# Loads of x, identity and masks reordered, weight rests moved from VectorE to GpSimd, a bias product moved, warming products dropped between turns, in a two-layer decoder on eight cores

## The chip, the cores and the metric

The kernel runs on the 8 cores of one Trainium2 chip, as two dies of four cores (0 to 3, 4 to 7). Each core computes one of eight batch rows from its own copy of the weights; the cores exchange nothing. The metric is the device time in microseconds of the slowest core. Engines in the rows: PE is TensorE (PEld its weight loads), DVE is VectorE, ACT ScalarE, POOL GpSimd, SPq and ACTq the queues of SyncE and ScalarE that issue transfers.

## What is computed

For x of 100 x 256 per row and a context of 361 x 192, with 16 heads of 16:

```python
x = x + L0_attn(_layernorm(x), w_Q, w_K, w_V)                 # 16 heads, softmax
x = x + L0_xattn(_layernorm(x), ctx, mask, Wq, Wk, Wv, Wo)    # 16 heads over 361 context rows
x = x + L0_ffn(_layernorm(x), ...)                            # shared 512 + 16 experts of 64, gated by top 4 of 16
x = x + L1_attn(_layernorm(x), Wq, bq, Wk, bk, Wv, bv, Wo, bo)  # causal, biases
x = x + L1_xattn(_layernorm(x), ctx, Wq, bq, Wk, bk, Wv, bv)  # one head of 256
x = x + L1_ffn(_layernorm(x), ...)                            # 8 experts of 704, top 2
```

The feed-forward weights are used as fp32 split in two parts: a rounded part and the rest, raw less rounded, so that three products (rounded by high, rest by high, rounded by low) give nearly fp32 results.

## The kernel before

Each engine has its own program, an ordered list of instructions with semaphore waits; the order is written by hand and nothing is rescheduled. What stands behind a waiting instruction on an engine waits with it. Six stages follow each other, each from a layer norm (numbered 0 to 5) to an addition to x.

**Layer norm.** VectorE takes the moments (L657, L659), adds epsilon (L661), subtracts the mean (L664); GpSimd raises the variance to the power -1/2 (`inverse_deviation`, L346); VectorE multiplies (L671); TensorE transposes the two halves with the identity (L1009), and ScalarE and VectorE copy one half each out of PSUM (L447, L681). Layer norm 1 has VectorE's rest of the keys (L692) between the subtraction and the multiplication.

**Start.** SyncE issues x, ctx, wkv0, wq0, wo0, mask and the first chunk of expert weights; ScalarE issues wqkv0, identity, hmask and causal. TensorE runs eight warming products on a zero tile (`keep_warm`, L1004) before it waits for the identity.

**Self-attention** (0 and 1). Four products for queries and keys (L1019), scores by groups of four heads (L1051, in attention 1 with the causal mask by L1050), a softmax by VectorE and ScalarE, transposes of the probabilities (`turn`, L1059) and values (L1066). TensorE takes a list `fill` of what to run between the turns: parts of the cross-attention's keys and warming products in attention 0, warming products in attention 1. Keys of the second half are staged by GpSimd (L357). In attention 1 TensorE then transposes the result (L1312), ScalarE copies it to `attnT` (L631) and TensorE projects it (L1318).

**Cross-attention 0** takes 16 heads through scores, minimum, exponential, three transposes (L1165), values (L1185) and a projection per group of four heads (`x0_project`, L1193, run at heads 13 and 14 and after the loop); reciprocals of the sums are turned by TensorE (L1175) and copied by VectorE (`x0_turned_reciprocal`, L812).

**Feed-forward.** Stage 0 has 3 chunks, stage 1 has 16, eight of them resident before the stage begins. Weights land raw; ScalarE rounds them piece by piece (L457: 6 pieces of 512 columns in stage 0, 3 of 704, 704 and 512 or 768 in stage 1), GpSimd forms the rests (L371) in order of chunk and piece, and VectorE forms some of stage 1's (`weight_rest`, L687): the three of chunk 2, while stage 0 ends, and the first of each of chunks 8 to 15. TensorE waits for the count of rests. Each chunk has gate and up products (L1227 to L1229), a gated hidden tile, transposes (L1257), its rounded part (ScalarE, L562) and rest (VectorE, L946), and down products. SyncE loads stage 1's chunks 0 to 3 when the second addition to x is done.

**Between stage 0's feed-forward and attention 1** TensorE runs `query_keys` (L1295, wqxT by the context keys) and then a product of the query bias with the context keys (L1301), one row in bank 3; ScalarE evacuates the row as `rowX` (L614) and TensorE adds it later to the scores of cross-attention 1 (L1324).

GpSimd's program from cross-attention 0 to attention 1, as one list:

```python
            rests(0, own[0][9:11])
            inverse_deviation(2)
            rests(0, own[0][11:])
            rests(1, own[1][:4])
            inverse_deviation(3)
            rests(1, own[1][4:6])
            stage_keys(1)
```

## Time and profile before

| | |
|---|---|
| time, 3 runs | 157.0, 156.33, 156.88 us; median 156.88 |
| profiled execution | 155.69 us, span 153.9 us on core 6 |
| spans of cores 0 to 7 | 153.5, 152.1, 153.8, 151.0, 153.3, 152.1, 153.9, 151.0 us |
| busy, core 6 | PE 138.3 us (90%), POOL 106.1 (69%), ACT 94.6 (61%), DVE 85.4 (55%) |
| chain that ended last | PE 59%, DMA 21%, DVE 9% |

The span is from a core's first instruction to its last. The chain that ended last is followed back from the last instruction to what released each step. Granted clock is TensorE's, as a share of 2.4 GHz. The profile shows core 6, the slowest; rows of core 7, one of the two fastest, come from the same execution.

### The profile page before, as it was taken

What the parts mean: (1) busy time and instruction counts of PE and PEld (TensorE: products, weight loads), DVE (VectorE), ACT (ScalarE), POOL (GpSimd) and SP (SyncE); (2) the same over time, 40 slices, a digit from 0 to 9 for tenths busy, and PEclk for the clock granted to TensorE, in tenths of its full rate; (3) what the DMA queues carried; (4) which work ended last, traced back from release to release, by engine and by line L of the source; (5) the groups of instructions that cost most, each with busy time, mean ns of one, the idle gap of its engine ahead of it and who ended that gap; (6) DMA issues with size and microseconds to landing.
All of it is one profiled execution on the core that took longest, in us unless ns stands there. A gap on an engine that the chain in (4) does not pass through costs nothing.

```text
span 153.9 us, 2714 instructions; the slowest of 8 cores (151.0 to 153.9 us)
## 1 busy us (share of the span) xinstructions
PE 138.3 (90%) x934; PEld 110.7 (72%) x938; DVE 85.4 (55%) x231; ACT 94.6 (61%) x204; POOL 106.1 (69%) x100
## 2 busy tenths in 40 slices
PE   6199999999997998989999878999999699989992
PEld 2086685856864676856685544799999599979992
DVE  0425728699864646996751625534434489735231
ACT  2112676599997598967866572453554999754230
POOL 1306126699849999809999572999087699999800
PEclk9956999999999999999999999999999999999999
DMA  4896725999951999989300000004699999800000
GB/s 97 234 269 201 299 77 139 318 260 295 313 179 32 332 328 355 353 299 403 156 4 0 0 0 0 4 0 122 227 357 305 322 312 317 298 0 0 0 4 27
DMA packets 6429, 27.84 MB, mean 181 GB/s; under 512 B 1692, under 2 KB 3024, under 8 KB 4496
## 3 DMA queue, kind: packets, MB, share of 16 engines
q1 hardware_dynamic: 5874, 26.77, 52.4%
q10 hardware_dynamic: 542, 0.90, 2.4%
q8 instruction: 8, 0.13, 0.3%
q14 instruction: 5, 0.04, 0.1%
HBM read 26.82 MB, written 0.10 MB: 175 GB/s over the span
## 4 chain that ended last, share of the span: by engine, by line
PE 59%; DMA 21%; DVE 9%; issue 4%; ACT 3%; POOL 0%; ACTq 0%; SPq 0%; DVEq 0%
DMA w_raw<-ffn_in 17%; PE ps L1227 8%; PE ps L1228 7%; PE ps L1229 7%; DMA ident<-ident_in 4%; PE ps L1051 4%; PE ps L1019 4%; PE ps L1066 3%; PE ps L1165 3%; PE ps L1059 2%; PE ps L1004 2%; PE ps L1185 2%; PE ps L1295 2%; PE ps L1009 2%; PE ps L1257 2%
## 5 line engine op out<-in xcount | busy, mean ns | idle before, releaser
L371 POOL TENSOR_TENSOR w_rest<-w_raw,w_rounded 128x512 fp32r<-128x512 f32 (+2 forms) x55 | 88.5, 1641 | 13.5 <-ACT w_rounded L457 13.3
L457 ACT ACTIVATE w_rounded<-w_raw 128x704 fp32r<-128x704 f32 (+2 forms) x64 | 44.6, 744 | 8.6 <-DMA w_raw<-ffn_in 8.6
L1227 PE MATMUL ps<-w_rounded,xh 128*100 128x352 f32 (+1 forms) x76 | 25.6, 336 | 0.0
L1228 PE MATMUL ps<-w_rest,xh 128*100 128x352 f32 (+1 forms) x76 | 25.4, 334 | 0.0
L1229 PE MATMUL ps<-w_rounded,xl 128*100 128x352 f32 (+1 forms) x76 | 25.3, 333 | 0.0
L1227 PE MATMUL ps<-w_rounded,hiddenTh 128*100 128x256 f32 x56 | 17.0, 303 | 3.1 <-DVE hiddenTl L946 3.1
L936 DVE SCALAR_TENSOR_TENSOR hidden<-sg,comb,ps 100x352 f32<-100x352 f32 x16 | 9.3, 578 | 15.0 <-PE ps L1229 9.8
L1228 PE MATMUL ps<-w_rest,hiddenTh 128*100 128x256 f32 x56 | 15.8, 281 | 0.0
L1229 PE MATMUL ps<-w_rounded,hiddenTl 128*100 128x256 f32 x56 | 15.6, 279 | 0.0
L687 DVE TENSOR_TENSOR w_rest<-w_raw,w_rounded 128x704 fp32r<-128x704 f32 (+1 forms) x11 | 14.3, 1309 | 0.0
L346 POOL TENSOR_TENSOR rstd<-veps,mhalf 100x1 f32<-100x1 f32 x6 | 3.3, 554 | 15.7 <-DVE veps L661 15.7
L946 DVE TENSOR_TENSOR hiddenTl<-ps,hiddenTh 128x300 fp32r<-128x300 f32 (+2 forms) x19 | 8.8, 462 | 9.5 <-ACT hiddenTh L562 9.2
L1229 PEld LDWEIGHTS ps<-w_rounded,xl 128*100 128x100 f32 x76 | 12.5, 164 | 0.8
L1228 PEld LDWEIGHTS ps<-w_rest,xh 128*100 128x100 f32 x76 | 12.5, 165 | 0.7
L1227 PEld LDWEIGHTS ps<-w_rounded,xh 128*100 128x100 f32 x76 | 12.5, 164 | 0.7
L553 ACT ACTIVATE sg<-ps 100x352 f32<-100x352 f32 (+1 forms) x17 | 8.0, 468 | 7.9 <-PE ps L1229 7.9
L1227 PEld LDWEIGHTS ps<-w_rounded,hiddenTh 128*100 128x100 f32 x56 | 9.2, 164 | 4.0 <-DVE hiddenTl L946 3.9
L562 ACT ACTIVATE hiddenTh<-ps 128x300 fp32r<-128x300 f32 (+2 forms) x19 | 7.8, 409 | 5.3 <-PE ps L1257 5.3
L1004 PE MATMUL ps<-idle 128*128 128x512 bf16 x29 | 9.7, 451 | 1.3 <-DVE idle L753 1.2
L527 ACT ACTIVATE pX<-pX,mx 100x361 f32<-100x361 f32 x16 | 9.5, 598 | 0.5 <-DVE mx L784 0.5
L1228 PEld LDWEIGHTS ps<-w_rest,hiddenTh 128*100 128x100 f32 x56 | 9.3, 166 | 0.0
L1229 PEld LDWEIGHTS ps<-w_rounded,hiddenTl 128*100 128x100 f32 x56 | 9.2, 165 | 0.0
(182 smaller groups left out, 260.4 us busy)
## 6 DMA issues: line engine op xcount, KB each, us to landing
w_raw<-ffn_in SPq DMA_DIRECT2D x12, 1088.0 KB, 8.0
w_raw<-ffn_in SPq DMA_DIRECT2D x3, 1536.0 KB, 9.4
w_raw<-ffn_in SPq DMA_DIRECT2D x4, 960.0 KB, 6.9
wqkv<-wqkv_in ACTq DMA_DIRECT2D x1, 768.0 KB, 6.4
wqkv<-wqkv_in SPq DMA_DIRECT2D x1, 768.0 KB
wq<-wq_in SPq DMA_DIRECT2D x1, 512.0 KB
wo<-wo_in SPq DMA_DIRECT2D x1, 512.0 KB
wkv<-wkv_in SPq DMA_DIRECT2D x1, 384.0 KB, 9.3
```

Source lines behind the costliest of these rows:

```text
L371: pool.tensor_tensor(rest[f][s][:, cols], raw[f][s][:, cols], rounded[f][s][:, cols].bitcast(F32), ALU.subtract).then_inc(weights[f].rest_ ...
L457: act.activation(rounded[f][s][:, cols], raw[f][s][:, cols], ACT.Copy).then_inc(weights[f].rounded, 1)
L527: act.activation(pX[:, h % RING, 0:S], pX[:, h % RING, 0:S], ACT.Exp, scale=-1.0, bias=mx[:, h:h + 1], accum_out=sm[:, h:h + 1]).then_inc( ...
L553: act.activation(gate if f == 0 and c > 0 else sg[c % len(sg)][:, 0:F.W], gate, ACT.Silu).then_inc(q.silu, 1)
L562: act.activation(hiddenTh[c % 2][:, 0:n, :], ps[:, turned_bank(f, c), 0:n * T], ACT.Copy).then_inc(q.hT, 1)
L687: dve.tensor_tensor(rest[1][s][:, cols], raw[1][s][:, cols], rounded[1][s][:, cols].bitcast(F32), ALU.subtract) \
L936: dve.scalar_tensor_tensor(h, sg[c % len(sg)][:, 0:F.W], comb[:, e:e + 1], up, ALU.mult, ALU.mult) \
L946: dve.tensor_tensor(hiddenTl[c % 2][:, 0:n, :], ps[:, turned_bank(f, c), 0:n * T].rearrange("p (b t) -> p b t", b=n), hiddenTh[c % 2][:, 0 ...
L1004: pe.matmul(ps[:, bank, :], idle[:, 0:128], idle[:], start=True, stop=True)
L1227: pe.matmul(out, lh, rh, start=start, stop=False)
L1228: pe.matmul(out, lh, rl, start=False, stop=False)
L1229: return pe.matmul(out, ll, rh, start=False, stop=stop)
```

## The change

SyncE issues x, identity and hmask, waits for x, and only then issues the other loads, causal among them; ScalarE issues wqkv0 alone. VectorE no longer forms the three rests of chunk 2: they are in GpSimd's list, in which the cuts between rests and powers move. The query bias product of L1301 moves from before layer norm 3 to behind attention 1, and ScalarE's evacuation of it with it. The warming products at the start become 13; those between the turns of both attentions and the three behind attention 1 go. Two projections and one reciprocal copy of cross-attention 0 change places.

```diff
-        DVE_STAGE2 = [(2, 0), (2, 1), (2, 2)]
...
         def by_dve(f, c, j):
-            return f == 1 and ((c, j) in DVE_STAGE2 or c >= RESIDENT and j == 0)
+            return f == 1 and c >= RESIDENT and j == 0
...
         def _(sp):
             sp.dma_start(x[:], x_in).then_inc(ld.x, 16)
+            sp.dma_start(ident[:], ident_in).then_inc(ld.ident, 16)
+            sp.dma_start(hmask[:], hmask_in).then_inc(ld.hmask, 16)
+            sp.wait_ge(ld.x, 16)
             sp.dma_start(ctx[:, :, 0:S], ctx_in).then_inc(ld.kv0, 16)
...
             sp.dma_start(mask[:], mask_in.partition_broadcast(T)).then_inc(ld.x0, 16)
+            sp.dma_start(causal[:], causal_in).then_inc(ld.const, 16)
...
-            rests(0, own[0][9:11])
+            rests(0, own[0][9:10])
             inverse_deviation(2)
-            rests(0, own[0][11:])
-            rests(1, own[1][:4])
+            rests(0, own[0][10:])
+            rests(1, own[1][:6])
             inverse_deviation(3)
-            rests(1, own[1][4:6])
+            rests(1, own[1][6:8])
             stage_keys(1)
...
-            rests(1, own[1][6:12])
+            rests(1, own[1][8:14])
...
-            rests(1, own[1][12:14])
+            rests(1, own[1][14:16])
             inverse_deviation(5)
-            rests(1, own[1][14:])
+            rests(1, own[1][16:])
...
             act.dma_start(wqkv0[:], wqkv0_in).then_inc(ld.w0, 16)
-            act.dma_start(ident[:], ident_in).then_inc(ld.ident, 16)
-            act.dma_start(hmask[:], hmask_in).then_inc(ld.hmask, 16)
-            act.dma_start(causal[:], causal_in).then_inc(ld.const, 16)
...
             turned_x(3)
-            x1_query_keys(1)
             round_weights(1, 2)
             act.wait_ge(scaled.biases, 1)
             self_attention(1)
+            x1_query_keys(1)
             round_weights(1, 1)
             act.wait_ge(att[1].aT_mm, 1)
...
+                if h == H - 3:
+                    x0_turned_reciprocal(g - 1)
                 if h in BY_DVE:
                     x0_evac(h)
                 if h % HG == 3:
                     x0_reciprocal(g)
-                if h % HG == 2 and h > HG:
+                if h % HG == 2 and HG < h < H - 2:
                     x0_turned_reciprocal(g - 1)
...
                     turned_rest(1)
-                    for c, j in DVE_STAGE2[:1]:
-                        weight_rest(c, j)
                     turned_rest(2)
-                    for c, j in DVE_STAGE2[1:]:
-                        weight_rest(c, j)
...
                     if s == 1 and u == 2:
-                        pe.wait_ge(x1.m_evac, 2)
+                        pe.wait_ge(x1.m_evac, 1)
...
-            keep_warm(8, 0)
+            keep_warm(13, 0)
...
-            self_attention(0, [lambda: x0_keys(0, 0), lambda: x0_keys(0, 1), lambda: keep_warm(1, 3), lambda: keep_warm(1, 3)])
+            self_attention(0, [lambda: x0_keys(0, 0), lambda: x0_keys(0, 1), lambda: None, lambda: None])
...
+                if h == H - 2:
+                    x0_project(0)
                 if h % HG == 3 and h > HG:
                     x0_values(h // HG - 1)
-                if h in (H - 3, H - 2):
-                    x0_project(h - (H - 3))
+            x0_project(1)
             x0_values(GROUPS - 1)
...
+            layer_norm(3)
+            keep_warm(2, 0)
+            turned_x(3)
+            self_attention(1, [lambda: None, lambda: None, lambda: None, lambda: None])
+            a = att[1]
+
             for k in range(KD):
                 last = pe.matmul(ps[0:1, 3, 0:S], bqkx[:, 0, k:k + 1], kX[:, k, :], start=k == 0, stop=k == KD - 1)
             last.then_inc(x1.m_mm, 1)
-            layer_norm(3)
-            keep_warm(2, 0)
-            turned_x(3)
-            self_attention(1, [lambda: None, lambda: keep_warm(1, 1), lambda: keep_warm(1, 1), lambda: keep_warm(1, 1)])
-            a = att[1]
-
-            keep_warm(3, 1)
             pe.wait_ge(a.o_done, 1)
```

## Rows read from the trace of the kernel before

**Rows 1.** Chain that ended last, core 6: start, us, what.

```profile
1.16 6.35 DMA ident<-ident_in
...
65.51 0.57 DVE hiddenTl L946
...
68.98 1.31 PE ps L1301 x4
...
81.19 0.22 PE ps L1004
81.42 0.65 PE ps L1066 x8
```

**Rows 2.** Timeline, core 6, start: start, us, engine, line, operation, count [idle before].

```profile
1.19 3.21 PE L1004 MATMUL ps<-idle 128*128 128x512 bf16 x8 [1.19 <-DVE idle L753]
...
4.70 0.34 SPq L294 DMA_DIRECT2D w_raw<-ffn_in  x1
5.36 0.43 DVE L657 BATCH_NORM_STATS2 stats<-x 100x6 f32<-100x256 f32 x1 [4.23 <-DMA x<-x_in]
...
8.80 3.58 PE L1019 MATMUL ps<-xnT,wqkv 128*128 128x100 f32 x16
```

**Rows 3.** Timeline, core 7, the same stretch and ScalarE's first rounding.

```profile
4.65 0.43 DVE L657 BATCH_NORM_STATS2 stats<-x 100x6 f32<-100x256 f32 x1 [3.52 <-DMA x<-x_in]
...
7.56 2.00 PE L1019 MATMUL ps<-xnT,wqkv 128*128 128x100 f32 x16
...
17.74 2.17 ACT L457 ACTIVATE w_rounded<-w_raw 128x512 fp32r<-128x512 f32 x4
```

**Rows 4.** Busy by stretch, core 6: PE, PEld, DVE, ACT, POOL; clock, DMA share, GB/s.

```profile
8.00:9.00 1.00, 1.00 (x5) 0.58 (x3) 0.26 (x1) 0.25 (x1) 0.00 (x0) 0.50 0.89 250
...
20.00:21.00 1.00, 0.94 (x12) 0.91 (x13) 0.54 (x1) 0.40 (x2) 0.00 (x0) 1.00 0.03 12
```

**Rows 5.** Timeline, core 6, the first four additions to x.

```profile
23.35 0.42 DVE L746 TENSOR_TENSOR x<-x,ps 100x256 f32<-100x256 f32 x1
...
46.86 0.42 DVE L842 TENSOR_TENSOR x<-x,ps 100x256 f32<-100x256 f32 x1 [0.77 <-PE ps L1193]
...
67.81 0.42 DVE L972 TENSOR_TENSOR x<-x,ps 100x256 f32<-100x256 f32 x1
...
84.90 0.42 DVE L750 TENSOR_TENSOR x<-x,ps 100x256 f32<-100x256 f32 x1 [2.09 <-PE ps L1318]
```

**Rows 6.** Timeline, core 7, the first two additions to x.

```profile
19.60 0.42 DVE L746 TENSOR_TENSOR x<-x,ps 100x256 f32<-100x256 f32 x1
...
43.09 0.42 DVE L842 TENSOR_TENSOR x<-x,ps 100x256 f32<-100x256 f32 x1 [0.77 <-PE ps L1193]
```

**Rows 7.** Timeline, core 6, GpSimd around layer norms 2 and 3.

```profile
46.85 2.50 POOL L371 TENSOR_TENSOR w_rest<-w_raw,w_rounded 128x512 fp32r<-128x512 f32 x2
...
49.84 15.00 POOL L371 TENSOR_TENSOR w_rest<-w_raw,w_rounded 128x512 fp32r<-128x512 f32 x11
69.18 0.55 POOL L346 TENSOR_TENSOR rstd<-veps,mhalf 100x1 f32<-100x1 f32 x1 [4.35 <-DVE veps L661]
```

**Rows 8.** Timeline, core 6, VectorE: variance of layer norm 2, first weight rest.

```profile
48.00 0.16 DVE L661 TENSOR_SCALAR veps<-ps 100x1 f32<-100x1 f32 x1
...
63.35 2.23 DVE L687 TENSOR_TENSOR w_rest<-w_raw,w_rounded 128x704 fp32r<-128x704 f32 x1
```

**Rows 9.** Timeline, core 7, VectorE's first weight rest.

```profile
58.67 3.17 DVE L687 TENSOR_TENSOR w_rest<-w_raw,w_rounded 128x704 fp32r<-128x704 f32 x1
```

**Rows 10.** Busy by stretch, core 7, columns as in rows 4.

```profile
64.00:66.00 2.00, 2.00 (x5) 1.22 (x5) 1.45 (x6) 0.00 (x0) 0.17 (x1) 0.50 0.99 339
```

**Rows 11.** Timeline, core 6, end of attention 1.

```profile
80.99 0.78 ACT L457 ACTIVATE w_rounded<-w_raw 128x704 fp32r<-128x704 f32 x1
...
82.86 0.39 PE L1312 MATMUL ps<-ident,attn_tok 100*128 100x100 f32 x2 [0.15 <-DVE attn_tok L742]
...
83.29 0.34 ACT L631 ACTIVATE attnT<-ps 128x200 f32<-128x200 f32 x1 [1.52 <-PE ps L1312]
```

## The prediction

> **What bounds the kernel now.** I read the page's head and the list of cores first, both in the table above: 153.9 us of span on the slowest core, 151.0 on the fastest, so the same program differs by 2.9 us between cores before anything is changed. The profiled execution took 155.69 us, 1.79 us of it outside the span; it lies 1.19 us under the median of 156.88 us, so I work out a gain inside the span and take it off the median.
>
> The chain that ended last comes next [rows 1]. It leads through the identity's load, which lands at 7.51 us, then almost wholly over TensorE. Three places on it belong to this change: a wait that ends at 65.51 us with VectorE's rest of the turned hidden values, the bias product of line 1301 (1.31 us, up to the transposes of layer norm 3), and a 0.22 us warming product between the turns of the second self-attention.
>
> The timelines of the start on two cores [rows 2, 3] show what a start is worth. On core 6 VectorE gets x at 5.36 us and the products of the first attention start at 8.80 us; their 16 matmuls take 3.58 us. On core 7 they start at 7.56 us and take 2.00 us, and the clock row of core 6 says why: 0.50, that is 1.2 GHz, while TensorE is busy [rows 4]. The eight warming products there end at 4.40 us, and TensorE then does nothing until the transposes. From the start of the products to the first addition to x core 6 needs 23.35 - 8.80 = 14.55 us, core 7 19.60 - 7.56 = 12.04 us [rows 2, 3, 5, 6]. From the first to the second addition both need the same: 23.51 and 23.49 us. So a start gain travels on at full size if nothing else is late.
>
> The first four additions to x on core 6 [rows 5] are my milestones: x1 23.35, x2 46.86, x3 67.81, x4 84.90 us.
>
> **The start.** x now shares its time with wqkv0 alone. TensorE's transposes need x plus the norm: on core 6 x at 5.36 gave transposes ready by about 7.4 us. x landed 0.71 us earlier on core 7. Its landing in the changed kernel is not shown; I bound it by no change (5.36) and by 3.6 us (an estimate: core 7's 4.65 us [rows 3] less somewhat more than the 0.71 us that crowding makes between two cores now), and take 4.4. The Trainium skill, page "DMA: Bandwidth & Descriptors", section "Anatomy of one DMA", puts about 2.0 us of fixed cost on a transfer; by that an undisturbed x would be there near 3.1 us, and no row here shows a load so quick under load. Then the warming products bind instead: 13 of them at 3.21 / 8 = 0.40 us each from 1.19 us end at 6.4 us. Transposes start at 6.4 to 6.7 us whatever x does below 4.5, and the products 1.3 us later (8.80 less the identity's 7.51), at 7.9 us. With TensorE at work without a pause from 1.19 us I expect 2.4 GHz for them, core 7's 12.04 us to x1, less 2 x 0.22 us for the two warming products that leave the turns: x1 at 7.9 + 12.04 - 0.44 = 19.5 us, 3.85 us sooner than core 6. If the clock stays low it is 7.9 + 14.55 - 0.44 = 22.0 us, 1.3 us sooner.
>
> **Who is late next: the bulk loads.** SyncE held ctx, wkv0, wq0, wo0, mask and the first expert chunk in its queue without a wait, the chunk last, at 4.70 to 5.04 us [rows 2]: some 0.6 us for each of its seven issues. Now all seven, causal among them, stand behind the wait for x: issued from about 4.3 to 8.3 us. The bytes are the same. On core 6 they were in at 20 us (12 GB/s in the next microsecond [rows 4]); on core 7 by 17.74 us, where ScalarE rounds them without a wait, 1.86 us before its x1 [rows 3, 6]. In the first 6 us the engines had moved about what they move now, so I take the loads to be in 0 to 1.5 us later, 0.5 in the middle: 20.5 us on core 6. ScalarE wants them at 19.5 - 1.86 = 17.6 us there, is 2.9 us late, and the keys of line 500 stand behind the four roundings (2.17 us). Layer norm 1 needs those keys only after its moments, which I put at 1.0 us of slack. So 1.9 us of the start's 3.85 stay in the loads: x2 gains 1.95 to 2.4 us; I take 2.2, x2 at 44.7 us. The bounds are 1.3 (cold start) and 3.85.
>
> **Moved projections and reciprocal.** Two matmuls change places with a transpose in a stretch where TensorE works throughout; I charge 0, bounds -0.3 and +0.3 us.
>
> **The middle.** GpSimd ran two weight rests (46.85, 2.50 us) ahead of layer norm 2's power although the variance was ready at 48.16 us (48.00 + 0.16) [rows 7, 8]. One rest fewer lets it go 1.1 us sooner. VectorE's rest of line 687 took 2.23 us on core 6 and 3.17 us on core 7 [rows 8, 9]. On core 6 it ended at 65.58 us, just after GpSimd's run of rests (49.84 + 15.00 = 64.84 [rows 7]); it kept the last hidden rest from running. Without it x3 comes about 15.6 + 3.4 = 19 us after x2 instead of 20.95 (core 7: L687 starts 58.67 - 43.09 = 15.58 after x2, the down product and the addition need 3.4 after that). That is 2 us off TensorE's chain, but not off the kernel's: layer norm 3 waits for GpSimd's power too. From 49.84 us it ran 11 rests in 15.00 us and was then idle for 4.35 us until 69.18 [rows 7]. Now one rest comes over from before layer norm 2 (1.25), and two more are put ahead of layer norm 3: 15.00 us less 8 narrow rests at 1.25 is 5.0 for three wide ones, 1.7 each, so 3.4: 15.00 + 1.25 + 3.4 = 19.7 us. Layer norm 2's power at x2 + 1.3, plus 0.55 and 19.7, frees GpSimd at x2 + 21.6 us. The variance is ready at x3 + 1.37 = x2 + 20.4, so the power waits for the rests: it runs at x2 + 21.6 against x2 + 22.32 before (69.18 - 46.86). Gain 0.7 of the 2 us. GpSimd's three more rests cost nothing later: the two ahead of the keys' staging are as many as before, and in the last block the eight instead of seven rests at some 1.7 each finish near 109.6 us, before the rounding of the ninth chunk.
>
> **The second self-attention.** The three warming products go: 3 x 0.22 = 0.66 us [rows 1]. Line 1301 no longer delays the transposes, 0.1 us. But it now runs right behind the last values, 1.31 us, where VectorE had the attention ready for the transposes 0.79 us after them (82.86 less 82.07) [rows 1, 11]; so the transposes of line 1312 start at 82.86 - 0.66 + 0.5 = 82.7 us, not 82.2. Behind line 1301 ScalarE's queue holds its evacuation (0.35, as attnT's copy) and then a rounding, which was done at 80.99 us in an idle stretch (0.78 [rows 11]); attnT stands behind both. Line 1301 ends at 82.65, plus 0.35 and 0.7: attnT at 83.8 instead of 83.29. Sum for this stage: 0.1 won ahead, 0.5 lost behind: -0.4 us. With the 0.7 of before x4 comes 0.3 us sooner against x2.
>
> **The gap that this makes.** TensorE ends query_keys about x2 + 20.3 and gets the normed x only at x2 + 22.6: an idle time of 2.3 us or more. On core 7 it had waited behind line 687's 3.17 us, and then the granted clock was 0.50 from 64 to 66 us [rows 10]. The full cost of a slow clock in an attention is 14.55 - 12.04 = 2.5 us (core 6 against 7 at the start); part of it falls on idle time, so I take 1.2 us, bounds 0 and 2.5. The Trainium skill says the same in "TensorE: Matmul & The Clock Gate", section "Why this matters for your kernels": idle gaps between bursts of matmuls bring the clock down to half. [...]
>
> From x4 on nothing is touched but GpSimd's share of the rests, and I let that stretch stand.
>
> **Sum.** 2.2 + 0.3 - 1.2 = 1.3 us: 156.88 - 1.3 = 155.6 us, span 152.6.
>
> **Rivals.**
> (a) *Both gains whole*: the loads are in by 18 us and the clock holds in the gap. Core 7 had its loads in time, and the clock doesn't fall on every core. 2.8 + 0.3 = 3.1 us: 153.8 us.
> (b) *The wait moves to the loads entirely*: ctx and wkv0, needed at about 13.5 us, and the chunk come 2 us later, as SyncE issues them some 3.3 us later. Then the start's gain is 1.3 or less and the clock's fall eats it: 156.88 - 1.3 - 0.3 + 1.2 = 156.5 us, no change. Speaks for it: SyncE's seven issues; against: equal bytes.
> (c) *Slower: GpSimd's queue ahead of layer norm 3 and the full slow clock.* The rests' 19.7 us make the gap, the whole attention runs at 1.2 GHz: 2.5 us instead of 1.2. It decides as soon as the start gives under 2.2 us; with the 1.3 of a cold start the sum is 1.3 + 0.3 - 2.5 = -0.9: 157.8 us.
> (d) *The change doesn't do what it says*: x lands no sooner, as wqkv0 was what it shared with; the start then wins only the clock. As warming ends at 6.4 us and x at 5.36 gives transposes at 7.4, the products start at 8.2: still 3.5 us ahead at x1, more than the loads pass on. Time as in the forecast; it counts in its chance.
>
> **Chances.** Forecast with (d) 0.46, (a) 0.17, (b) 0.21, (c) 0.16. 0.5% is 0.8 us here, about what a measurement of this kernel can tell from no change. Faster: 0.46 + 0.17 = 0.63, less 0.03 for its upper edge: 0.60. Same 0.23, slower 0.17. The range goes from (a) to (b) and a little into (c): 153.7 to 157.3; the likeliest case alone is 154.6 to 156.2.
>
> **What would show it.** Right: identity no longer in the chain; products of the first attention near 7.9 us in 2.00 us; a wait of ScalarE's line 457 for the expert load at 18 to 21 us; no DVE line 687 before 100 us; GpSimd without idle time up to layer norm 3's power, TensorE idle for over 2 us before it and 0.50 in the clock rows; attnT behind a rounding. Wrong: no such idle time, or ScalarE not waiting for the load (then faster, (a)); products near 7.9 us but in 3.6 us (then (b) or (c)).

## The result and the profile after

The changed kernel takes 160.78 us in the median (159.96 to 161.81, 4 runs), beside 156.94 us (156.33 to 157.00) for the kernel before on the same chip: ratio 1.0251, 95% interval 1.0168 to 1.0333. It is slower by 3.8 us; 155.6 us were predicted, and the time lies above the range. Medians count every run and the ratios leave disturbed ones out, so the two need not agree to the last half per cent, and the profiled executions of experiments 4, 5, 7 and 13 are among those left out.

The profiled execution took 160.42 us with 158.6 us of span on its slowest core, core 3. The list of cores: all lie 3 us or more above the 151.0 us that the best core had before, and none has its full clock.

```profile
core 3: 158.6 us, clock 0.957
core 4: 154.0 us, clock 0.975
```

The page's chain, by engine and line. GpSimd's weight rests are new in it (POOL 13%, 0% before) and x's load stands where the identity's stood; expert loads were in it before too (17%).

```profile
PE 51%; DMA 17%; POOL 13%; ACT 6%; DVE 5%; SPq 3%; issue 3%; DVEq 0%; ACTq 0%
DMA w_raw<-ffn_in 13%; POOL w_rest L374 12%; PE ps L1226 8%; PE ps L1227 8%; PE ps L1228 8%; PE ps L1017 4%; DMA x<-x_in 4%; ACT pX L527 2%; PE ps L1256 2%; PE ps L1049 2%; PE ps L1064 2%; ACT w_rounded L457 2%; PE ps L1191 1%; PE ps L1163 1%; PE ps L1183 1%
```

I read the additions to x (x1 to x4, and the last, x6) on all eight cores, as in [rows 5, 6]. Medians over the cores of the one profiled execution of each kernel, in us:

| stretch | before | after | cores after |
|---|---|---|---|
| start to x1 | 22.07 | 20.06 | 19.6 to 22.9 |
| x1 to x2 (cross-attention 0) | 23.5 | 27.8 | 24.8 to 30.5 |
| x2 to x3 (expert block 0) | 21.0 | 18.4 | 17.9 to 19.1 |
| x3 to x4 (self-attention 1) | 17.1 | 21.1 | 20.5 to 24.5 |
| x4 to x6 | 65.4 | 65.3 | 65.2 to 65.9 |

So the start won 2.0 us and the expert block 2.6; cross-attention 0 lost 4.3, self-attention 1 lost 4.0, the rest stands.

**Cross-attention 0.** Timeline of core 7, SyncE's queue and TensorE's start, answering to [rows 2, 3]. x was ordered first and reached VectorE at 5.32 us, not sooner than before (4.65). All big loads stand behind it, the first expert chunk last, ordered at 8.65 us.

```profile
0.74 0.41 SPq L282 DMA_DIRECT2D x<-x_in  x1
...
5.32 0.70 SPq L286 DMA_DIRECT2D ctx<-ctx_in  x1
...
8.65 0.44 SPq L297 DMA_DIRECT2D w_raw<-ffn_in  x1
```

```profile
1.19 5.23 PE L1002 MATMUL ps<-idle 128*128 128x512 bf16 x13 [1.19 <-DVE idle L753]
...
8.21 2.00 PE L1017 MATMUL ps<-xnT,wqkv 128*128 128x100 f32 x16
```

The chain of core 7 from 8 to 32 us (start, length, what) then has one road: the chunk, ScalarE's four roundings, the keys' copy that stands behind them in its queue, VectorE's rest of the keys, the normed x, the transposes, the query products.

```profile
8.65 14.74 DMA w_raw<-ffn_in
...
23.95 1.65 ACT w_rounded L457 x3
25.61 0.37 ACT kTh L500
...
26.00 0.04 DVE kTl L692
...
26.45 0.35 DVE xn L671
...
26.84 0.69 PE ps L1007 x2
27.53 0.90 PE ps L1119 x2
28.43 3.37 PE ps L1017 x16
```

ScalarE's wait and TensorE's idle time on the same core. The query products take 3.57 us here (the chain counts the last 3.37 of them) and 2.98 to 3.58 us on five more cores, where core 4, with 2.68 us of waiting, had 2.00.

```profile
23.42 2.19 ACT L457 ACTIVATE w_rounded<-w_raw 128x512 fp32r<-128x512 f32 x4 [5.11 <-DMA w_raw<-ffn_in]
```

```profile
26.84 0.69 PE L1007 MATMUL ps<-ident,xn 100*128 100x100 f32 x2 [2.88 <-DVE xn L671]
```

Over the eight cores ScalarE waits 1.66 to 5.11 us for the chunk, 2.9 in the median. With the 24.0 us of experiment 8, where the products still take 2.00 us (cores 4 and 6) the stretch is 24.0 + wait - 0.9, the 0.9 us read off these two; where they took 3.6 (cores 1, 2, 3 and 7) it is 2.3 us more than that on each, on core 0 2.4 and on core 5 1.2.

A late chunk is not the new start's alone. With the old start no core waited in the profile of the kernel before, but cores 0 and 6 of experiment 4 waited 2.98 and 3.44 us, and there too the query products took 3.5 to 3.6 us. In the changed kernel all eight cores waited.

On four cores (0, 1, 5 and 7) the clock had fallen before any idle time. Core 0, TensorE, without a pause; the same keys and values took 1.46 and 1.89 us on every core before. Under it core 0 by stretch (columns as in [rows 4]).

```profile
17.74 1.64 PE L1064 MATMUL ps<-V,pT 100*100 100x17 f32 x16
19.22 2.72 PE L1101 MATMUL ps<-ctx,wkv 96*128 96x362 f32 x4
21.74 3.62 PE L1027 MATMUL ps<-wkv,ctx 96*128 96x256 f32 x8
```

```profile
16.00:18.00 2.00, 2.00 (x22) 1.75 (x20) 0.54 (x1) 1.34 (x4) 1.19 (x9) 1.00 0.98 389
...
20.00:22.00 2.00, 2.00 (x5) 1.20 (x4) 1.86 (x7) 1.20 (x3) 0.49 (x1) 0.50 0.42 94
```

**Self-attention 1.** Core 6, GpSimd, answering to [rows 7]. Its power for layer norm 3 comes 21.5 us after x2 (44.86), while x3 stood ready at 62.79.

```profile
46.77 19.66 POOL L374 TENSOR_TENSOR w_rest<-w_raw,w_rounded 128x512 fp32r<-128x512 f32 x14
66.37 0.58 POOL L349 TENSOR_TENSOR rstd<-veps,mhalf 100x1 f32<-100x1 f32 x1
```

TensorE of core 6: 3.42 us idle, the products at half speed, and at the end the bias product, 2.56 us instead of 1.38, after over 14 us without a pause.

```profile
67.39 0.57 PE L1007 MATMUL ps<-ident,xn 100*128 100x100 f32 x2 [3.42 <-DVE xn L671]
...
68.36 3.71 PE L1017 MATMUL ps<-xnT,wqkv 128*128 128x100 f32 x16
...
80.45 1.70 PE L1064 MATMUL ps<-V,pT 100*100 100x17 f32 x16
82.08 2.56 PE L1306 MATMUL ps<-kX,bqkx 128*1 128x361 f32 x4
```

ScalarE behind it, answering to [rows 11]: evacuation, rounding, and only then the turned attention at 85.73 us.

```profile
84.69 0.46 ACT L614 ACTIVATE rowX<-ps 1x361 f32<-1x361 f32 x1 [3.53 <-PE ps L1306]
85.05 0.77 ACT L457 ACTIVATE w_rounded<-w_raw 128x704 fp32r<-128x704 f32 x1
85.73 0.31 ACT L631 ACTIVATE attnT<-ps 128x200 f32<-128x200 f32 x1
```

**Expert block 0** needs 17.9 us on four cores and 18.8 to 19.1 on the others. Those got the chunks of the last block late: core 3's ScalarE waits with the SiLU behind it.

```profile
57.40 0.79 ACT L457 ACTIVATE w_rounded<-w_raw 128x704 fp32r<-128x704 f32 x1 [2.12 <-DMA w_raw<-ffn_in]
```

### The profile page after: what moved, and what is told of

It is laid out like the page before. It is cut to its first block, busy times and chain, and to the rows that moved or that the text cites. A ratio compares the mean times of both kernels' runs of the same rounds, so it can differ in the third digit from the quotient of the medians.

```text
span 158.6 us, 2712 instructions; the slowest of 8 cores (154.0 to 158.6 us)
## 1 busy us (share of the span) xinstructions
PE 142.4 (90%) x935; PEld 114.5 (72%) x935; DVE 82.9 (52%) x228; ACT 94.5 (60%) x204; POOL 111.3 (70%) x103
## 4 chain that ended last, share of the span: by engine, by line
PE 51%; DMA 17%; POOL 13%; ACT 6%; DVE 5%; SPq 3%; issue 3%; DVEq 0%; ACTq 0%
DMA w_raw<-ffn_in 13%; POOL w_rest L374 12%; PE ps L1226 8%; PE ps L1227 8%; PE ps L1228 8%; PE ps L1017 4%; DMA x<-x_in 4%; ACT pX L527 2%; PE ps L1256 2%; PE ps L1049 2%; PE ps L1064 2%; ACT w_rounded L457 2%; PE ps L1191 1%; PE ps L1163 1%; PE ps L1183 1%
## 5 line engine op out<-in xcount | busy, mean ns | idle before, releaser
L374 POOL TENSOR_TENSOR w_rest<-w_raw,w_rounded 128x704 fp32r<-128x704 f32 (+2 forms) x58 | 93.6, 1651 | 11.7 <-ACT w_rounded L457 11.5
L1226 PE MATMUL ps<-w_rounded,xh 128*100 128x352 f32 (+1 forms) x76 | 25.6, 336 | 0.0
L1227 PE MATMUL ps<-w_rest,xh 128*100 128x352 f32 (+1 forms) x76 | 25.4, 334 | 0.0
L687 DVE TENSOR_TENSOR w_rest<-w_raw,w_rounded 128x704 fp32r<-128x704 f32 x8 | 10.6, 1325 | 0.0
L1007 PE MATMUL ps<-ident,xn 100*128 100x100 f32 x12 | 3.2, 312 | 7.0 <-DVE xn L671 7.0
```

The source lines that it names most:

```text
L374: pool.tensor_tensor(rest[f][s][:, cols], raw[f][s][:, cols], rounded[f][s][:, cols].bitcast(F32), ALU.subtract).then_inc(weights[f].rest_ ...
L687: dve.tensor_tensor(rest[1][s][:, cols], raw[1][s][:, cols], rounded[1][s][:, cols].bitcast(F32), ALU.subtract) \
L1226: pe.matmul(out, lh, rh, start=start, stop=False)
L1227: pe.matmul(out, lh, rl, start=False, stop=False)
```

## The experiments

The letters under an expectation (L, M, G and so on) are those that it gives to its theory and its rival. Fifteen kernels, in four lots (1 to 4, 5 to 8, 9 to 12, 13 to 15 ran together). The ratio is to the kernel before on the same chip; stretches are medians over the cores of the profiled run.

| kernel | us (before) | ratio, 95% | to x1 | x1-x2 | x2-x4 |
|---|---|---|---|---|---|
| before | | | 22.1 | 23.5 | 38.05 |
| after | 160.78 (156.94) | 1.025, 1.017 to 1.033 | 20.1 | 27.8 | 39.6 |
| e1_no_wait | 158.44 (156.77) | 1.011, 1.006 to 1.016 | 20.4 | 25.0 | 39.3 |
| e2_start_only | 158.14 | 1.009, 1.003 to 1.014 | 20.4 | 25.6 | 38.06 |
| e3_rest_of_change | 157.97 | 1.007, 1.003 to 1.011 | 21.4 | 24.0 | 39.6 |
| e4_rests_only | 156.09 | 0.994, 0.989 to 0.999 | 22.3 | 24.0 | 37.24 |
| e5_bias_only | 157.36 (156.19) | 1.003, 0.999 to 1.007 | 22.5 | 23.5 | 39.9 |
| e6_fill_gaps | 159.93 | 1.024, no interval | 20.4 | 28.2 | 38.9 |
| e7_rests_four | 157.61 | 1.004, 0.999 to 1.009 | 23.0 | 23.8 | 37.4 |
| e8_projection_only | 155.75 | 0.997, 0.992 to 1.001 | 22.3 | 24.0 | 37.6 |
| e9_combined | 153.50 (156.44) | 0.983, 0.978 to 0.987 | 20.9 | 24.9 | 35.4 |
| e10_chunk_first | 152.00 | 0.973, 0.968 to 0.978 | 20.7 | 23.5 | 35.6 |
| e11_turn_warmings | 160.74 | 1.037, 1.030 to 1.044 | 20.4 | 25.6 | 39.8 |
| e12_bias_with_warmings | 158.56 | 1.014, 1.008 to 1.020 | 22.6 | 23.5 | 40.0 |
| e13_start_mended | 157.87 (156.67) | 1.003, 0.999 to 1.007 | 21.4 | 24.0 | 39.6 |
| e14_bias_back | 158.88 | 1.011, 1.005 to 1.017 | 20.1 | 25.4 | 38.3 |
| e15_both_mended | 157.77 | 1.002, 0.997 to 1.007 | 20.5 | 24.0 | 38.4 |

**1. Without the wait for x.**

```diff
             sp.dma_start(hmask[:], hmask_in).then_inc(ld.hmask, 16)
-            sp.wait_ge(ld.x, 16)
             sp.dma_start(ctx[:, :, 0:S], ctx_in).then_inc(ld.kv0, 16)
```

> The changed kernel without SyncE's wait for x; x, identity and head mask still come first in its queue. Theory L (the wait holds the loads back, the first expert chunk comes late, ScalarE stands before its four roundings with the keys and so layer norm 1 behind it, and TensorE's clock falls in the idle time that this makes): the chunk is issued near 6 us instead of 8.65 to 11.2, ScalarE's line 457 waits 0 to 1.5 us instead of 1.7 to 5.1, the stretch from the first to the second addition to x is 23.5 to 25 us instead of 24.8 to 30.5, the query products of cross-attention 0 take 2.00 us on nearly all cores; the time falls from 160.8 to 156 to 157.5 us. Rival M (the loss lies in the moved projections, the moved reciprocal or the two warming products taken out of attention 0, not in the wait): the stretch stays at 25 to 30 us and the time at 160 us or above.

The chunk was ordered at 6.1 to 7.5 us; ScalarE's wait fell to under 1.4 us on six cores but was 2.8 and 4.4 on two. The stretch shrank by 2.8 us, but the time stays above L's range: four cores had slow keys (1.8 to 2.8 us), three of them with a wait of 0.3 to 1.4 us only. So the wait is one cause, and a second is left. The 25.0 us lie at the edge of both forecasts, and M's 160 us were not met either.

**2. The start alone**, on the kernel before.

```diff
             sp.dma_start(x[:], x_in).then_inc(ld.x, 16)
+            sp.dma_start(ident[:], ident_in).then_inc(ld.ident, 16)
+            sp.dma_start(hmask[:], hmask_in).then_inc(ld.hmask, 16)
+            sp.wait_ge(ld.x, 16)
...
+            sp.dma_start(causal[:], causal_in).then_inc(ld.const, 16)
...
-            keep_warm(8, 0)
+            keep_warm(13, 0)
```

> The kernel before with the start of the change alone: x, identity and head mask first on SyncE, the wait for x, causal on SyncE, 13 warming products. Theory L: the first addition to x comes at 19.6 to 23 us as in the changed kernel, the second at 45 to 50.7 us, later than before on most cores; from there on as before; 158.5 to 160 us. Rival M: the second addition comes 2 us sooner than before and the time is 154.5 to 155.5 us.

Slower than before by 0.9%, just under L's range in us. The cores split in two: x1 at 22.4 us or later gives a stretch of 23.5 us, x1 at 20.5 or sooner one of 25.2 to 29.1. What is won at x1 is lost by x2, and more. M falls. Here the warming products between turns are in place and the keys took 1.46 us on every core, yet on four of the six cores that waited for the chunk the query products took 3.0 to 3.6 us: idle time alone can bring the fall.

**3. All but the start:** the changed kernel with the diff of experiment 2 undone, `causal`, `hmask` and `ident` again on ScalarE.

```diff
-            keep_warm(13, 0)
+            keep_warm(8, 0)
```

> The changed kernel with the start as before (SyncE's and ScalarE's loads in the old order without a wait, 8 warming products); all other edits are in. Theory L: from the first to the second addition to x 23.5 to 24.1 us as before; from the second to the fourth 39.2 to 42.5 us instead of 38.0 to 39.7, from the idle time ahead of layer norm 3 with the slow clock behind it, and from the bias product with its evacuation and a rounding ahead of the copy of the turned attention; 157.5 to 159 us. Rival M: the loss of the first stretch is here and the time is 160 us or more.

As L said in the middle. The two halves, 1.009 and 1.007, make 1.016; together they made 1.025, which is more, but not clear of the noise in the three ratios. The first stretch was 23.97 to 23.99 us on five cores and 25.0 on three, and these three had slow keys: the second cause is in this half.

**4. The rests alone.**

```diff
-        DVE_STAGE2 = [(2, 0), (2, 1), (2, 2)]
...
-            rests(0, own[0][9:11])
+            rests(0, own[0][9:10])
             inverse_deviation(2)
...
-            rests(1, own[1][:4])
+            rests(1, own[1][:6])
             inverse_deviation(3)
```

> The kernel before with VectorE's three weight rests given to GpSimd alone, GpSimd's cuts as in the changed kernel. Theory G (GpSimd's 19.7 us of rests hold layer norm 3's power to 21.5 us after the second addition to x, TensorE stands idle for over 2 us and its clock falls): third addition 17.9 to 19.1 us after the second instead of 20.8 to 21.5, the fourth 38.5 to 39.8 us after it instead of 38.0; 157.5 to 158.5 us. Rival H (the rest on VectorE was the bound and the idle time costs nothing): fourth addition 36 to 37.3 us after the second, 155 to 156 us.

Nearer to rival H: 156.09 us, and six of the eight cores lie in H's range. GpSimd held the power to 21.5 us as G said, but TensorE was idle for 0.7 to 2.2 us only, as the bias product fills 1.4 us of the hole here. From x2 to x4 it is 0.8 us less on the six cores whose products took 2.00 us, and 0.6 to 0.8 more on the two where the clock fell (1 and 7: 38.7, 38.9). The edit by itself is a small gain. Cores 2 and 7 had the same idle time, 2.16 and 2.15 us, and only core 7's products were slow (first core 2; the row of core 7 has 8 of its 16, all 16 took 3.10 us):

```profile
68.23 0.56 PE L1004 MATMUL ps<-ident,xn 100*128 100x100 f32 x2 [2.16 <-DVE xn L670]
...
69.19 2.00 PE L1014 MATMUL ps<-xnT,wqkv 128*128 128x100 f32 x16
```

```profile
68.86 0.56 PE L1004 MATMUL ps<-ident,xn 100*128 100x100 f32 x2 [2.15 <-DVE xn L670]
...
69.82 1.39 PE L1014 MATMUL ps<-xnT,wqkv 128*128 128x100 f32 x8
```

**5. The bias product alone** (moved behind the values, six warming products out).

```diff
-                last = pe.matmul(ps[0:1, 3, 0:S], bqkx[:, 0, k:k + 1], kX[:, k, :], start=k == 0, stop=k == KD - 1)
...
             layer_norm(3)
...
-            self_attention(1, [lambda: None, lambda: keep_warm(1, 1), lambda: keep_warm(1, 1), lambda: keep_warm(1, 1)])
-            keep_warm(3, 1)
+            self_attention(1, [lambda: None, lambda: None, lambda: None, lambda: None])
+                last = pe.matmul(ps[0:1, 3, 0:S], bqkx[:, 0, k:k + 1], kX[:, k, :], start=k == 0, stop=k == KD - 1)
```

> The kernel before with one edit: the bias product and its evacuation moved behind the second self-attention's last values and the six warming products of that attention taken out. Theory P (the bias product's 1.31 us stood in the idle time ahead of layer norm 3 and cost nothing there; behind the values it costs, and the idle time that it leaves lets the clock fall): TensorE idle ahead of layer norm 3 for 2 us or more instead of 0 to 0.5, query products after it in 2.8 to 3.6 us instead of 2.00 on most cores, second to fourth addition 39.5 to 41 us instead of 38.05 in the median; 158 to 159 us. Rival Q (the move wins the 0.1 us ahead and the 0.7 us of warming products): 37.5 us, 156.3 us.

P's sum for the stretch was met (39.9 us), but not by P's road; the time (1.003, with 1 in the interval) does not tell P from Q. The idle time ahead of layer norm 3 was at most 1.2 us, not 2, and all query products took 2.00 us, so P's mechanism there did not act. The loss of 1.8 us lies at the end: x3 to x4 18.9 us, with the bias product in 2.04 to 2.56 us on seven cores. The eighth had 1.38 there, and 17.8 us. TensorE of core 0, and its clock by stretch:

```profile
80.24 1.64 PE L1066 MATMUL ps<-V,pT 100*100 100x17 f32 x16
81.81 2.56 PE L1307 MATMUL ps<-kX,bqkx 128*1 128x361 f32 x4
```

```profile
78.00:80.00 2.00, 2.00 (x27) 2.00 (x25) 1.16 (x3) 1.67 (x4) 2.00 (x2) 1.00 0.03 8
...
82.00:84.00 2.00, 2.00 (x4) 0.26 (x2) 0.59 (x2) 0.00 (x0) 2.00 (x3) 0.50 0.00 0
```

**6. Both idle times filled.**

```diff
+            keep_warm(12, 2)
             layer_norm(1)
...
+            keep_warm(12, 0)
             layer_norm(3)
```

> The changed kernel with 12 warming products put into each of the two idle times of TensorE: ahead of layer norm 1's transposes and ahead of layer norm 3's. The waits stay, only the clock is kept up. Theory C (the clock's fall in the idle times is a price of its own): all query products of both stages take 2.00 us, the bias product 1.3 us; second to fourth addition 37.5 to 38.5 us instead of 39.6; first to second 1 to 1.6 us shorter where the products took 3 to 3.6 us; 157.5 to 159 us instead of 160.8. Rival W (the waits alone are the loss): unchanged, 160 to 161.5 us.

All query products took 2.00 us, and x2 to x4 fell to 38.0 us on three cores, 38.9 in the median: the clock in that gap is worth 0.7 to 1.6 us. The direction is C's, but the median lies above C's 37.5 to 38.5 us, since the bias product was still slow on five cores (2.03 to 2.47 us), and the time of 159.93 us lies above C's 159. The first stretch is inconclusive: on seven cores the keys had come slow before the filler, and its 2.75 to 3.03 us then delayed the transposes itself.

**7. Four pieces ahead of layer norm 3 instead of six, and four instead of two behind it.**

```diff
-            rests(1, own[1][:6])
+            rests(1, own[1][:4])
             inverse_deviation(3)
-            rests(1, own[1][6:8])
+            rests(1, own[1][4:8])
             stage_keys(1)
```

> The kernel before with VectorE's three rests given to GpSimd, but only four instead of six of the last block's pieces ahead of layer norm 3's power. Theory G: the power is no longer held (GpSimd done 3.4 us sooner, 18.2 us after the second addition), the transposes of layer norm 3 come 1.2 to 2 us sooner, TensorE's idle time ahead of them is under 1 us; second to fourth addition 35.5 to 36.5 us against 37.24 with six pieces and 38.05 before; 154.5 to 155.5 us. Rival: what bounds the stage next (the bias product of 1.31 us, behind which the transposes stand, or ScalarE's roundings and table load ahead of the turned x) gives 37 us as with six.

The power was free at last (GpSimd waited 1.03 us for the variance), and the rows show no idle time ahead of the transposes of layer norm 3 on any core. But x3 to x4 took 18.9 us instead of 17.1, and the kernel missed its forecast by 2 us (37.4 us from x2 to x4, 157.61 us): my own cut had put two more pieces ahead of the staging of the keys (experiment 9 has two pieces there and 17.1 us). Core 0, GpSimd:

```profile
64.97 0.56 POOL L345 TENSOR_TENSOR rstd<-veps,mhalf 100x1 f32<-100x1 f32 x1 [1.03 <-DVE veps L660]
65.48 6.74 POOL L370 TENSOR_TENSOR w_rest<-w_raw,w_rounded 128x704 fp32r<-128x704 f32 x4
72.19 1.67 POOL L356 TENSOR_TENSOR kst<-k,hmask 128x400 f32<-128x400 f32 x2
```

**8. The moved projections and reciprocal alone.**

```diff
...
+                if h == H - 2:
+                    x0_project(0)
                 if h % HG == 3 and h > HG:
                     x0_values(h // HG - 1)
-                if h in (H - 3, H - 2):
-                    x0_project(h - (H - 3))
+            x0_project(1)
...
```

> The kernel before with the moved output projections of cross-attention 0 and the moved reciprocal alone. Theory: a projection of 0.5 us now stands between the last two groups of values and one more follows the last turn, so the first to the second addition takes 24.0 us instead of 23.5 (and 25.0 instead of 24.1), 157.2 to 157.5 us. Rival: it stays 23.5 us as forecast, and the 0.5 us come from the two warming products taken out of attention 0.

As the theory said, 23.98 to 24.01 us on six cores; but x2 to x3 took 20.5 us instead of 21.0, and nothing is left at x3. Where VectorE has no rests in that block the 0.5 us are not given back (experiments 13 and 4: 24.0 and 23.5, then 17.9 both). TensorE of core 0, where one projection stands between the last two groups of values:

```profile
42.50 0.72 PE L1187 MATMUL ps<-pXT,vS 128*32 128x100 f32 x24
43.15 0.68 PE L1195 MATMUL ps<-wo,oT 128*100 128x256 f32 x2
43.75 0.72 PE L1187 MATMUL ps<-pXT,vS 128*32 128x100 f32 x24
```

**9. A combined kernel**, on the kernel before: `keep_warm(13, 0)` at the start; VectorE's three rests to GpSimd, with

```diff
+            rests(1, own[1][:4])
             inverse_deviation(3)
+            rests(1, own[1][4:6])
             stage_keys(1)
...
+            rests(1, own[1][12:16])
             inverse_deviation(5)
```

> The kernel before with 13 warming products at the start, VectorE's three rests given to GpSimd with four pieces of the last block ahead of layer norm 3's power, two ahead of the staging of the keys and four instead of two ahead of layer norm 5's; the bias product, the warming products between turns, the projections and the loads stay as before. Theory: products of attention 0 in 2.00 us on most cores (first addition 20 to 21 us); 17.9 us from the second to the third addition on cores whose loads are in time; 17.1 us from the third to the fourth as before, since the staging of the keys is no longer behind two more rests (18.9 us with eight pieces ahead of it); second to fourth 35 to 36.5 us against 38.05 before: 153.5 to 155 us. Rival: the gain of the middle is taken back by rests that come late for layer norms 4 and 5 (fourth to fifth addition over 9.0 us) or in the last block (over 56.9 us), 156 to 157 us.

35.0 us from x2 to x4 on four cores, 35.8 to 36.0 on four, 17.1 us from x3 to x4 on all, and nothing taken back later. The first stretch still has 26.2 to 28.4 us on four cores: those with x1 at 20 us and a wait of 2.3 to 3.5 us for the chunk. GpSimd of core 0:

```profile
47.06 16.27 POOL L370 TENSOR_TENSOR w_rest<-w_raw,w_rounded 128x512 fp32r<-128x512 f32 x12
64.44 0.55 POOL L345 TENSOR_TENSOR rstd<-veps,mhalf 100x1 f32<-100x1 f32 x1 [1.11 <-DVE veps L660]
64.96 3.45 POOL L370 TENSOR_TENSOR w_rest<-w_raw,w_rounded 128x704 fp32r<-128x704 f32 x2
68.41 1.66 POOL L356 TENSOR_TENSOR kst<-k,hmask 128x400 f32<-128x400 f32 x2
```

**10. The chunk ahead of 512 KB that nobody needs before 40 us.**

```diff
-            for dst, src in ((wq0, wq0_in), (wo0, wo0_in)):
-                sp.dma_start(dst[:], src).then_inc(ld.x0, 16)
+            sp.dma_start(wq0[:], wq0_in).then_inc(ld.x0, 16)
...
             load_chunk(0, 0)
+            sp.dma_start(wo0[:], wo0_in).then_inc(ld.wo, 16)
...
```

> The combined kernel with the load of the cross-attention's output weights (512 KB) issued behind the first expert chunk instead of ahead of it, on a semaphore of its own. Theory L: the chunk lands 1 to 2 us sooner, ScalarE waits for it on no core, the first to the second addition takes 23.5 us on every core also where the first addition comes at 20 us; 0.5 to 1.5 us faster than the combined kernel. Rival: the stretch does not change, since the chunk is bound by its own transfer, or another load (the cross-attention's) is late in its stead; same time.

23.5 us on all eight cores, also where x1 comes at 20.2 us; the longest wait is 1.00 us (below, core 7). It is the fastest kernel here, 4.4 us faster than before. The Trainium skill says of DMAs in one queue (DMA: Bandwidth & Descriptors, section "Two DMAs through the same engine are not ordered") that descriptors start in order though they need not complete so; the run agrees in so far as, with 512 KB taken from in front of the chunk, the cores whose ScalarE waited started their roundings at 19.0 to 19.5 us instead of 20.4 to 21.7; the chunk was also ordered 0.8 us sooner (3.6 to 4.2 us instead of 4.3 to 5.0), and the two parts were not tried apart.

```profile
19.45 2.19 ACT L456 ACTIVATE w_rounded<-w_raw 128x512 fp32r<-128x512 f32 x4 [1.00 <-DMA w_raw<-ffn_in]
```

**11. The changed kernel with the warming products between turns back.**

```diff
-            self_attention(0, [lambda: x0_keys(0, 0), lambda: x0_keys(0, 1), lambda: None, lambda: None])
+            self_attention(0, [lambda: x0_keys(0, 0), lambda: x0_keys(0, 1), lambda: keep_warm(1, 3), lambda: keep_warm(1, 3)])
...
-            self_attention(1, [lambda: None, lambda: None, lambda: None, lambda: None])
+            self_attention(1, [lambda: None, lambda: keep_warm(1, 1), lambda: keep_warm(1, 1), lambda: keep_warm(1, 1)])
```

> The changed kernel with the warming products between the turns of both self-attentions put back, nothing else. Theory V (they hold the clock: without them it falls while TensorE works without a pause on turns and values): the context's keys take 1.46 us and its values 1.89 us on all 8 cores, where the changed kernel had 1.83 to 2.72 and 2.66 to 3.62 us on four of them; the bias product 1.38 us on all; 0.5 to 1.5 us faster than the changed kernel, 159.5 us. Rival: the slow clock comes from the idle time and not from their absence: keys still slow on some cores, 161 us.

Keys in 1.46, values in 1.89, bias product in 1.38 us on all eight cores: V's mechanism holds. Its time does not: 159.5 us were expected and 160.74 came (the kernel before ran 156.44 in this lot), so that no gain in time is shown. The wait for the chunk, up to 4.05 us, and the gap ahead of layer norm 3 still take the clock: query products of 3.3 to 3.7 us on four cores in the first stretch, of 2.9 to 3.4 us on seven in attention 1. TensorE of core 7:

```profile
18.41 0.38 PE L1002 MATMUL ps<-idle 128*128 128x512 bf16 x1
18.63 0.80 PE L1064 MATMUL ps<-V,pT 100*100 100x17 f32 x8
19.27 1.46 PE L1101 MATMUL ps<-ctx,wkv 96*128 96x362 f32 x4
```

**12. As 5, with all warming products kept.**

```diff
-            for k in range(KD):
-                last = pe.matmul(ps[0:1, 3, 0:S], bqkx[:, 0, k:k + 1], kX[:, k, :], start=k == 0, stop=k == KD - 1)
-            last.then_inc(x1.m_mm, 1)
             layer_norm(3)
...
             keep_warm(3, 1)
+            for k in range(KD):
+                last = pe.matmul(ps[0:1, 3, 0:S], bqkx[:, 0, k:k + 1], kX[:, k, :], start=k == 0, stop=k == KD - 1)
```

> The kernel before with the bias product and its evacuation moved behind the second self-attention's last values, all its warming products kept. Theory V: the bias product takes 1.38 us on all 8 cores instead of 2.04 to 2.56 us on seven of them without the warming products; third to fourth addition 18.3 to 18.7 us (17.1 plus the bias product and a rounding ahead of the attention's copy), against 18.9 us without them; 157 to 157.5 us. Rival: slow bias products with the warming ones in place.

The bias product takes 1.38 us everywhere, and x3 to x4 still 18.9 us: 17.1 plus the bias product and the copy that waits behind a rounding. Stretch and time (158.56 us) lie above what was expected, 18.3 to 18.7 and 157 to 157.5 us. Core 6 of experiment 5, without the warming products and with the clock held, needed 17.8 us, so leaving them out saves 1.1 us, and on the other cores the clock takes 1.1 back. The move itself costs 1.8 us with them, and 0.7 without them if the clock holds (core 6 of experiment 5).

**13 to 15. The parts put together in the changed kernel.** 13: no wait, `wo0` behind the chunk, attention 0's warming products back. 14: the bias product back ahead of layer norm 3 with attention 1's three warming products between turns. 15: both.

```diff
-            sp.wait_ge(ld.x, 16)
...
             load_chunk(0, 0)
+            sp.dma_start(wo0[:], wo0_in).then_inc(ld.wo, 16)
...
+                last = pe.matmul(ps[0:1, 3, 0:S], bqkx[:, 0, k:k + 1], kX[:, k, :], start=k == 0, stop=k == KD - 1)
             layer_norm(3)
```

> The changed kernel without SyncE's wait for x, with the cross-attention's output weights loaded behind the first expert chunk, and with the two warming products between the turns of attention 0 put back. Theory: the first addition comes at 20 to 22 us, the second 24.0 us after it on all cores (23.5 plus the moved projection), keys in 1.46 us everywhere; second to fourth still 39.6 us; 156.5 to 158 us. If something else of the change lies in the start, the stretch stays above 24.2 us on several cores.

> The changed kernel with the bias product and its evacuation back ahead of layer norm 3 and the three warming products between the turns of the second attention back; the start as changed. Theory: the second to the fourth addition takes 37.2 us on cores where TensorE's idle time ahead of layer norm 3 stays under 2 us, 38.7 us where the clock falls, against 39.6 us (median) in the changed kernel; 157.5 to 159.5 us. Rival: the loss there is GpSimd's queue alone, and it stays at 39 us or more.

> The edits of the last two together; what is left of the change are the rests on GpSimd, the moved projections and reciprocal, x, identity and head mask first, causal on SyncE, 13 warming products. Theory: 24.0 us from the first to the second addition, 37 us from the second to the fourth: 153.5 to 155.5 us, faster than the kernel before. If a cause is missing, 156 us or more.

13: 23.97 to 24.00 us on all eight cores, keys in 1.46 us on all. The start's loss is accounted for. 14: 38.3 us, between theory and rival: 37.2 to 38.2 where the gap was 0.7 to 1.2 us, 38.4 to 39.9 where it was 2.1 to 2.2 us. 15: both, and yet only 1.002: 157.77 us where 153.5 to 155.5 were expected. The first stretch is mended, but x2 to x4 stays at the 38.4 us of experiment 14, not 37, with idle times of 2.0 to 2.2 us on four cores and the output product slow on five (1.91 to 2.03 us against 1.11). The three warming products behind the values were not put back in 14 and 15; whether they account for the slow output product was not tried. GpSimd's hold on layer norm 3 is left too, and experiment 9, which has neither that hold nor these slow products, takes 35.4 us.

## Why the prediction was wrong

**The start.** Products at 7.9 us in 2.00 us, x1 at 19.5: measured 7.7 to 9.1 in 2.00 us on seven cores, x1 20.06 in the median. Near. The gain of 3.85 us was taken against core 6, one of the late ones; over all cores x1 won 2.0 us. This is the first step that failed, by its size.

**x lands sooner (4.4 us).** No: 4.84 to 6.52 us. Rival (d) was true there, and cost little, as said; its start of the products at 8.2 us is what core 6 did (8.27), though its own terms, 7.4 and 1.3, make 8.7. The 2.0 us of fixed cost that the prediction quotes from the Trainium skill (DMA: Bandwidth & Descriptors, section "Anatomy of one DMA — SWDGE (gpsimd) path") are given there for transfers that GpSimd issues. SyncE issues x, and no core had it near the 3.1 us made from them.

**Who is late next.** The mechanism was right, and its size came out: wait 2.9 us (median 2.9), slack 1.0 (0.9), 1.9 lost (2.0). Part of that is luck: the chunk was rounded from 21.7 us on in the median, not 20.5, and ScalarE stood before it at 18.3, not 17.6, two misses that mostly cancel. **The step that failed is that this was all.** I priced the fall of the clock for the gap ahead of layer norm 3 and not for the idle time that the late chunk makes ahead of layer norm 1, nor for TensorE without its warming products. Slow products are worth 2.3 us there, on cores 1, 2, 3 and 7. Of the 4.3 us of the stretch 2.0 are the wait and 0.5 the projections; the 1.8 that are left, a remainder of medians, are the clock's. With 2.0 won at x1, x2 comes 2.45 us later (48.33 against 45.88); predicted were 2.2 sooner.

**Moved projections, charged 0 with a bound of 0.3.** 0.5 us, outside the bound (experiments 8, 13).

**The middle.** GpSimd's power at x2 + 21.6: 21.5. The gain of 0.7 from the rests: 0.8 (experiment 4). x3 came at 17.9 instead of 19, so the gap was 3.4 us instead of 2.3 on four cores. Attention 1 was to lose 0.4: 0.7 with the clock held (experiment 5, core 6). The clock's 1.2 us: 1.5 (experiment 4, 38.7 to 38.9 against 37.2). Sum predicted +0.9 us, measured +1.55. Right in kind, small in size; slow query products on all eight cores (2.85 to 3.71 us) came with the bias product gone from the gap, while with it in the gap only two cores each of experiments 4 and 14 had them.

**Warming products as a pure gain (0.44 and 0.66 us).** Wrong: they held the clock. The keys took 1.46 us on all 96 cores of the twelve kernels that keep them in attention 0 (before and experiments 2, 4, 5, 7 to 13 and 15), and more on 25 of the 40 cores of the five that lack them (after 4, experiment 1 4, 3 3, 6 7, 14 7).

**The rivals.** (c) was nearest, with the side right and the place half: its clock fell in two stages instead of one. But its 157.8 us, the slowest time of any branch, is still 3.0 us short of the measured one, because the start was taken as a gain on every branch. (a) does not follow from its own terms: with the loads in by 18 us the whole 3.85 us would have come through, not 2.8.

## What to carry to other kernels

A gain at the start is worth what the next in-order queue lets through: before moving an instruction earlier, list what stands ahead of it on each engine and when that one's data lands, on the median core and not on the slowest. Each idle time of TensorE that an edit opens has two prices, the wait and the half clock of the work behind it (here up to 2.3 us, and at times nothing), and each needs to be asked for separately. Order loads by the time at which somebody waits for them: moving 512 KB behind the chunk was worth 1.5 us, holding everything back for a 100 KB tensor made the chunk later and x no sooner.

## What the hardware showed that I had not expected

The clock fell to 0.50 while TensorE had no idle time at all, behind the transposes of 100x100 and values of 100x17, on 25 of 40 cores without two 128x512 products among them and on none of 96 with them (rows of core 0 above; experiments 5, 11, 12). The Trainium skill (TensorE: Matmul & The Clock Gate, section "Loop structure matters more than you think") has it that matmuls stay at full clock when they follow one another without waits. Here they did so and fell; the measurement decides.

Equal idle times did not end alike: 2.15 us took one core down and 2.16 us left another at full speed (experiment 4).

x, 100 KB, ordered at 0.74 us, came at 4.84 to 6.52 us with only the identity, the head mask and 768 KB of weights beside it, no sooner than with some 3 MB more ordered in the first 6 us (4.63 to 5.53 before, and 3.32 to 6.34 over the other kernels that leave the start's order as it was or move only `wo0`). Why was not tried.
